# One transformer layer on eight cores: the last two token tiles as one job per step, part of their projection moved into the last attention pass, feature block outermost in the results

## The edit

Tiles 6 and 7 become one job at each of F, G and H. Their projection is split by the groups of heads: `f6` transposes and divides the first two groups of both tiles (eight of twelve heads), `O6` transposes the first 96 features back (evicted by ScalarE), and `V6` puts `h_all` (by a product with the unit matrix) and the first half of the projection into a bank, which stays open ("kept"). These three stand in the last pass. In TAIL, `F6` does the last group of both tiles, `G6` the other 96 features and `H6` adds the second half into the kept bank. The statistics and the norm of these tiles read that bank; ScalarE copies it to `h_all` (`last_copied`), and GpSimd's last bias addition waits for that. In Y the loop over the six feature blocks is now outside that over the two tiles. In PLAN two `d` are left out, and from the row behind `m22` on the places of `s`, `h`, `W3`, `W4`, `W5`, F, G, X and x jobs are others.

```diff
 s m22 h
-h s h s h h s h s
-I0 I1 s h s I2
-
-h I3 s h s s
-h h h s s h h
-h s h s W3 s
-F4 F5 s h h
-h h b0 s G4 G5 s H4 s H5 s
-l1 m42 h s s h s h h
-s
-I4 I5 X00 h x001 X01 X02 g0 h h X03 X04 h W4 x011 X05 g1 X10 X11 h X12 X13 X14 X15 x021 x031 d s h
-W5 s s
-x042 d h s
-h x102 s x122 h s h
+h s h s h h h s s h h I0
+
+I1 I2 s s h
+
+h s h s I3 h s h s h s
+h h s
+s F4 F5 s
+
+G4 s b0 h h s G5 s H4 s H5 s h l1 h s W3 s h m42 h s
+W4 s
+h I4 I5 g0 X00 h x001 X01 X02 g1 h X03 h x011 X04 x021 X05 X10 X11 h x031 X12
+X13 X14 X15 W5 h h s h x042 s x102
+s h
+h s x122 h s h
 s s
-x142 h h s h s a h b1 h h F6
+f6 x142 s h h O6 s h V6 s a h b1 h h F6
 """
 TAIL = """
-Y0 G6 F7 Y2 G7 H6 H7 d d l2 d m62 Y4 I6 I7 y0 y2 d X20 X21 y4 X22 X23 b2 X24 X25 g2 x202 x222 d d d x242 Y6 y6
+Y0 G6 Y2 H6 d d l2 d m62 Y4 I6 I7 y0 y2 d X20 X21 y4 X22 X23 b2 X24 X25 g2 x202 x222 d d d x242 Y6 y6
 """
...
+            def divide_last(kind):
+
+                dve.wait_ge(job_mm[kind], 1 if kind == "f" else LAST + 1)
+                n = 2 * H // 3 if kind == "f" else H // 3
+                here = slice(0, n) if kind == "f" else slice(H - n, H)
+                heads = bank((kind, (LAST,)))[:, 0:2 * n * 2 * D].rearrange("p (t h e) -> p t h e", t=2, e=2 * D)
+                sums = rsum[:, LAST:TB, here]
+                link(nc.vector.reciprocal(sums, heads[:, :, :, D]))
+                for t in range(2):
+                    last = tt(o_nat[:, LAST + t].rearrange("p (h d) -> p h d", d=D)[:, here], heads[:, t, :, 0:D],
+                              sums[:, t].unsqueeze(2).broadcast_to([P, n, D]), ALU.mult)
+                last.then_inc(job_out[kind], 1)
+
+            def last_stats():
+
+                dve.wait_ge(job_mm["H"], LAST + 1)
+                for t in range(LAST, TB):
+                    nc.vector.bn_stats(st2[:, t], bank(("H", (LAST,)))[:, (t - LAST) * C:(t - LAST + 1) * C]
+                                       ).then_inc(late_measured, 1)
...
+                if kind == "f" or kind == "F" and t == LAST:
+
+                    pe.wait_ge(heads_out, 4 * HG - (1 if kind == "f" else 0))
+                    groups = range(HG - 1) if kind == "f" else (HG - 1,)
+                    places = itertools.product(range(LAST, TB), groups)
+                    for n, (tile, g) in enumerate(places):
+                        last = turn(f32[:, n * P:(n + 1) * P], o_sb[:, g, tile * P:(tile + 1) * P], ident[:])
...
+                if kind == "V":
+
+                    last = mm(f32[:, 0:2 * C], ident[:], h_all[:, LAST:TB].rearrange("p t c -> p (t c)"),
+                              start=True, stop=False)
+                    pe.wait_ge(*out_of(("O", at)))
+                    for n in range(2):
+                        last = mm(f32[:, n * C:(n + 1) * C], oT[:, LAST + n, 0], wp[:, 0], start=False, stop=False)
+                if kind == "H" and t == LAST:
+                    pe.wait_ge(*out_of(("G", at)))
+                    for n in range(2):
+                        last = mm(f32[:, n * C:(n + 1) * C], oT[:, LAST + n, 1], wp[:, 1], start=False, stop=(n == 1))
...
                 if kind == "Y":
 
                     pe.wait_ge(job_out["W"], 6)
-                    for i in range(2):
-                        for j in range(HB):
-
-                            pe.wait_ge(*hidden_done(group_of(t), j))
+                    for j in range(HB):
+
+                        pe.wait_ge(*hidden_done(group_of(t), j))
+                        for i in range(2):
                             last = mm(f32[:, i * C:(i + 1) * C], hq[:, j, (t + i) * P:(t + i + 1) * P], w2T[:, j],
-                                      start=(j == 0), stop=(j == HB - 1))
+                                      start=(j == 0 and i == 0), stop=(j == HB - 1 and i == 1))
```

More of the change, by code:

```diff
@@ L11 @@
+import itertools
 from contextlib import ExitStack
@@ L135 @@
 s m22 h
-h s h s h h s h s
-I0 I1 s h s I2
-h I3 s h s s
-h h h s s h h
-h s h s W3 s
-F4 F5 s h h
-h h b0 s G4 G5 s H4 s H5 s
-l1 m42 h s s h s h h
-s
-I4 I5 X00 h x001 X01 X02 g0 h h X03 X04 h W4 x011 X05 g1 X10 X11 h X12 X13 X14 X15 x021 x031 d s h
-W5 s s
-x042 d h s
-h x102 s x122 h s h
+h s h s h h h s s h h I0
[9 more added lines that the diff above has]
+h s x122 h s h
 s s
-x142 h h s h s a h b1 h h F6
+f6 x142 s h h O6 s h V6 s a h b1 h h F6
 """
 TAIL = """
-Y0 G6 F7 Y2 G7 H6 H7 d d l2 d m62 Y4 I6 I7 y0 y2 d X20 X21 y4 X22 X23 b2 X24 X25 g2 x202 x222 d d d x242 Y6 y6
+Y0 G6 Y2 H6 d d l2 d m62 Y4 I6 I7 y0 y2 d X20 X21 y4 X22 X23 b2 X24 X25 g2 x202 x222 d d d x242 Y6 y6
 """
-PE_JOBS = "ABCDEFGHIXYW"
+PE_JOBS = "ABCDEFGHIXYWfOV"
+LAST = TB - 2
 DVE_LOW = (1, 3)
@@ L179 @@
 ALL_WORK = FIRST_WORK + WORK + LAST_WORK
-BY_ACT = {(k, t) for k in "AC" for t in range(TH)} | {("A", 4)} | {("D", 0), ("D", 2)} | {("G", 6), ("G", 7), ("I", 6)}
+BY_ACT = {(k, t) for k in "AC" for t in range(TH)} | {("A", 4)} | {("D", 0), ("D", 2)} | {("G", LAST), ("O", LAST), ("I", LAST)}
 def jobs():
-    found, turn = {}, 0
+    found, turn, kept = {}, 0, None
     for part, work in enumerate((FIRST_WORK, WORK, LAST_WORK)):
@@ L198, in jobs @@
                 found[kind, at] = 4
-            else:
+            elif (kind, at) == ("H", (LAST,)):
+                found[kind, at] = kept
+                kept = None
+            else:
+                if turn % banks == kept:
+                    turn += 1
                 found[kind, at] = turn % banks
+                if kind == "V":
+                    kept = turn % banks
                 turn += 1
@@ L326, in layer @@
         job_out = {k: sem(f"{k}_out") for k in PE_JOBS}
-        job_act = {k: sem(f"{k}_act") for k in "ACDGI"}
+        job_act = {k: sem(f"{k}_act") for k in "ACDGIO"}
+        last_normed, last_copied, last_divided = (sem(n) for n in ("last_normed", "last_copied", "last_divided"))
         def out_of(job):
@@ L333, in out_of @@
                 return job_out["B"], at[0] - TH + 1
+            if job == ("H", (LAST,)):
+                return last_copied, 1
             mine = [other for other in BANK if other[0] == kind and (other in BY_ACT_JOBS) == (job in BY_ACT_JOBS)]
@@ L355, in copies @@
                         bank(job, F16)[:, 0:H // 2 * P].rearrange("p (i n) -> p i n", n=P))
+            if kind in "OG" and t == LAST:
+                return (oT[:, LAST:TB, "OG".index(kind)],
+                        bank(job)[0:KC, 0:2 * P].rearrange("p (t n) -> p t n", t=2))
             if kind == "G":
@@ L516, in add_bias @@
                 pool.wait_ge(scales_loaded, 16 * 7)
+                if g == 2:
+                    pool.wait_ge(last_copied, 1)
                 hv = h_all[:, first:first + n]
@@ L557, in copy_out @@
             def copy_out(kind, t):
-                act.wait_ge(job_mm[kind], t + 1)
+                act.wait_ge(job_mm[kind], 1 if kind == "O" else t + 1)
                 dst, src = copies(kind, t)
@@ L618, in _ @@
                         gelu_out(at[0], j)
-                elif kind in "ACDGI" and (kind, at[0]) in BY_ACT:
+                elif kind == "m" and at[0] == LAST:
+                    act.wait_ge(last_normed, 1)
+                    nc.scalar.activation(h_all[:, LAST:TB].rearrange("p t c -> p (t c)"),
+                                         bank(("H", (LAST,)))[:, 0:2 * C], ACT.Copy).then_inc(last_copied, 1)
+                elif kind in "ACDGIO" and (kind, at[0]) in BY_ACT:
                     copy_out(kind, at[0])
@@ L825, in second_norm @@
                 for t in range(first, first + n):
-                    last = ts(xf[:, t], h_all[:, t], mv2[:, t, 0:1], ra2[:, t:t + 1], ALU.subtract, ALU.mult)
-                link(last)
+                    src = bank(("H", (LAST,)))[:, (t - LAST) * C:(t - LAST + 1) * C] if first == LAST else h_all[:, t]
+                    last = ts(xf[:, t], src, mv2[:, t, 0:1], ra2[:, t:t + 1], ALU.subtract, ALU.mult)
+                if first == LAST:
+                    last.then_inc(last_normed, 1)
+                    dve.wait_ge(last_normed, 1)
+                else:
+                    link(last)
                 tiles = xf[:, first:first + n]
@@ L904, in _ @@
                             "Y": scale_result, "y": add_result}
-                    if kind in does:
+                    if kind == "f" or kind == "F" and at[0] == LAST:
+                        divide_last(kind)
+                    elif kind == "H" and at[0] == LAST:
+                        last_stats()
+                    elif kind in does:
                         does[kind](at[0])
@@ L1018, in wait_for_bank @@
                 kind, at = job
+                if job == ("H", (LAST,)):
+                    return
                 before = job_before(job)
@@ L1068, in job @@
                         last = turn(bank((kind, at), F16)[:, i * P:(i + 1) * P], src, ident_h[:])
-                if kind == "F":
+                if kind == "f" or kind == "F" and t == LAST:
[4 more added lines that the diff above has]
```

(18 more changed lines are left out.)

## The program it belongs to

```python
h = token_table[x] + segm_table[mask] + positions            # (8, 1024, 192)
n = layernorm(h)                                             # over 192 features
q, k, v = split(n @ qkv_weight.T)                            # 12 heads of 16
q, k = layernorm(q) * 16 ** -0.5, layernorm(k)               # over the 16 of a head
a = softmax(q @ k.T) @ v                                     # 1024 x 1024 per head
h = h + a @ proj_weight.T
n = layernorm(h)
xq = round(clip(n / mean(alpha_a1), -8, 7))
x1 = gelu(xq @ quant(w1).T * alpha_w1 * mean(alpha_a1) + b1) # 768 hidden
hq = round(clip(clip(x1, -10, 10) / mean(alpha_a2), -8, 7))
h = h + hq @ quant(w2).T * alpha_w2 * mean(alpha_a2) + b2
```

## The kernel as it stood

| what | value |
|---|---|
| time, median of 3 runs | 182.23 us (181.95 to 183.29) |
| the profiled execution's own time | 182.41 us |
| its span, slowest core | 180.6 us (cores 177.9 to 180.6) |
| PE busy | 159.8 us, 89% of the span |
| ACT busy | 123.5 us, 68% |
| DVE busy | 104.4 us, 58% |
| exponentials (L581) | 96 of 1026 ns |
| score matmuls (L983) | 288, mean 311 ns |
| head matmuls (L1012) | 768, mean 387 ns |

### Profiler output for the unedited kernel

How to read it: one execution, slowest core, us unless ns; L and a number is a source line. 1 busy time by engine, 2 the same in 40 slices (tenths; PEclk the granted TensorE clock), 3 DMA queues, 4 the chain that set the end, 5 groups by cost and what they waited for, 6 DMA issues and landing times.

```text
span 180.6 us, 3859 instructions; the slowest of 8 cores (177.9 to 180.6 us)
## 1 busy us (share of the span) xinstructions
PE 159.8 (89%) x1534; PEld 83.8 (46%) x1534; DVE 104.4 (58%) x336; ACT 123.5 (68%) x160; POOL 39.0 (22%) x59
## 2 busy tenths in 40 slices
PE   0599999868999999997999999999998997989492
PEld 0558666523434534342343556334543343368481
DVE  5138369771233598968141537830466597847882
ACT  2002258497588579958999866999798999950190
POOL 6781002107500000258990000040002000000200
PEclk9999999999999999999999999999999999999758
DMA  3999480000000000000000000000000000000031
GB/s 28 190 159 164 147 195 17 4 0 0 4 0 2 4 0 0 4 2 5 0 4 0 0 4 0 4 0 4 0 0 4 0 4 2 0 0 4 0 131 44
DMA packets 3481, 5.08 MB, mean 28 GB/s; under 512 B 1052, under 2 KB 2600, under 8 KB 3464
## 3 DMA queue, kind: packets, MB, share of 16 engines
q1 hardware_dynamic: 2912, 4.04, 8.4%
q0 software_dynamic: 384, 0.79, 4.0%
q10 hardware_dynamic: 168, 0.01, 0.1%
HBM read 4.05 MB, written 0.79 MB: 27 GB/s over the span
## 4 chain that ended last, share of the span: by engine, by line
PE 69%; ACT 12%; DVE 9%; DMA 3%; issue 3%; POOL 2%; ACTq 1%; DVEq 0%
PE ps_o L1012 21%; PE ps_s L983 12%; ACT probs L581 8%; PE ps_j L1058 5%; PE ps_s L1058 3%; DMA gelu<-in_L_tok_segm_table 3%; PE ps_j L1068 3%; PE ps_j L1084 3%; PE ps_s L957 2%; PE ps_j L1110 2%; ACT gelu L591 2%; PE ps_j L1073 2%; PE ps_s L930 2%; PE ps_s L933 2%; PE ps_j L957 1%
## 5 line engine op out<-in xcount | busy, mean ns | idle before, releaser
L581 ACT ACTIVATE probs<-ps_s 128x1024 f32<-128x1024 f32 x96 | 92.0, 1026 | 16.6 <-PE ps_s L983 15.8
L1012 PE MATMUL ps_o<-probs,v_sb 128*32 128x256 f32 x768 | 55.3, 387 | 0.9 <-DVE o_sb L794 0.5
L983 PE MATMUL ps_s<-qT,kT 64*128 64x256 f16 (+1 forms) x288 | 35.3, 311 | 3.6 <-ACT probs L581 3.4
L1012 PEld LDWEIGHTS ps_o<-probs,v_sb 128*32 128x32 f32 x768 | 18.1, 108 | 22.6 <-issue 11.5
L983 PEld LDWEIGHTS ps_s<-qT,kT 64*128 64x128 f16 x288 | 9.7, 94 | 31.3 <-ACT probs L581 14.3
L518 POOL TENSOR_TENSOR h_all<-h_all,b_row 128x384 f32<-128x384 f32 (+1 forms) x3 | 3.8, 1270 | 71.4 <-DVE xq L830 71.4
L500 POOL TENSOR_TENSOR stack<-qk_n,stack 128x384 f16<-128x384 f32 x6 | 5.7, 958 | 44.0 <-DVE stack L757 28.1
L796 DVE COPY o_sb<-ps_o 128x256 f32<-128x256 f32 (+1 forms) x9 | 4.6, 512 | 9.4 <-PE ps_o L1012 9.4
L839 DVE TENSOR_SCALAR gelu<-gelu,ia,qlo 128x256 f32<-128x256 f32 (+1 forms) x18 | 7.6, 452 | 2.8 <-ACT gelu L591 2.7
L1068 PE MATMUL ps_j<-ident_h,stack 128*128 128x128 f16 x96 | 7.9, 220 | 1.4 <-DVE stack L763 0.8
L591 ACT ACTIVATE gelu<-ps_j,b_sb,s_sb 128x256 f32<-128x256 f32 (+1 forms) x15 | 8.4, 653 | 0.0
(11 more groups left out here) (169 smaller groups left out, 231.2 us busy)
## 6 DMA issues: line engine op xcount, KB each, us to landing
w_nat<-in_L_ffn_w SPq DMA_DIRECT2D x2, 576.0 KB, 10.0
hn<-in_positions SPq DMA_DIRECT2D x2, 384.0 KB
gelu<-in_L_ffn_alpha_a SPq DMA_DIRECT2D x1, 384.0 KB, 5.5
out<-h_all SPq DMA_DIRECT2D x1, 384.0 KB, 2.5
out<-h_all SPq DMA_DIRECT2D x2, 192.0 KB, 2.2
wqk_nat<-in_L_attn_qkv_weight SPq DMA_DIRECT2D x1, 288.0 KB, 6.3
wv<-in_values_weight_t SPq DMA_DIRECT2D x1, 144.0 KB
wp<-in_proj_weight_t SPq DMA_DIRECT2D x1, 144.0 KB, 10.3
```

Source lines behind the costliest of these rows:

```text
L581: nc.scalar.activation(probs[:, u % PROBS, 2 * pair:2 * pair + 2], ps_s[:, 2 * pair:2 * pair + 2], ACT.Exp, scale=SCORE_SCALE).then_inc(ex ...
L983: last = mm(to, kT[rows, head // 2, m * P:(m + 1) * P], qT[rows, head // 2, first:first + width], start=True, stop=True)
L1012: last = mm(ps_o[32 * j:32 * (j + 1), columns], v_sb[:, m, (GH * group + j) * VE:(GH * group + j) * VE + 2 * D], src, start=(n == 0 and ha ...
```

## Measured

New time over old: 0.9957, so close to no change.

The changed kernel took 181.52 us (median of 10 runs, 181.0 to 182.42), the one before 182.37 us beside it (181.56 to 183.29): ratio 0.9957 with a 95% interval of 0.9939 to 0.9976, or 0.8 us less. The profiled execution took 181.25 us, its slowest core 179.5 us.

A forecast was written before the change was run, and what follows sets the result against it. ScalarE and TensorE were taken as almost equally loaded where the change acts, with one TensorE-VectorE chain behind the last exponential. Terms -1.5 +1.8 -1.1 -0.2 made 1.0 us less: 181.2 us, range 179.3 to 183.2.

The forecast's parts named there:

- The chain behind the last exponential gets 1.5 us shorter: From last head copy to statistics: joined tiles and no attention addition, about 4.05 us instead of 5.6, giving back 1.5 us.
- The last exponential comes 1.7 to 1.9 us later: Last pass: some 2.5 us more TensorE work and a 0.38 us ScalarE eviction delay the last exponential 1.7 to 1.9 us.
- Two keep-busy blocks and the spread score steps give 1.1 us: Before the last exponential: two 0.64 us blocks vanish, one on the chain, and score steps spread between projection jobs; 1.1 us.
- The last feed-forward job gains nothing from its loop order: Tail: the keep-busy blocks ahead of the last feed-forward job decide its start, so its new loop order gains nothing.
- A shorter idle time of TensorE may keep the clock: Tail, at granted clock 0.50: shorter TensorE idle could keep it higher, at most 0.3 us on average, summed as 0.2.

## Afterwards

### Why the forecast was right in its outcome and wrong in some of its steps

The forecast was 1.0 us less and 0.8 us less was measured (ratio 0.9957, 0.9939 to 0.9976). The main cause is the new order of the list ahead of the last pass: with that alone, and the old jobs and the old loop, the kernel took 181.11 us beside 182.06 (ratio 0.9946, 0.9914 to 0.9977), and its stages, measured between events that all the kernels have, show 0.69 us less, where the whole change shows 0.66. Nearly all of that lies ahead of the last pass: in the 32 us up to the gelu table load ScalarE waited 4.34 us in all for TensorE before and 3.70 us in the new order. Its longest wait that the order changed, 1.09 us, stood behind four head steps in a row (1.93 us of TensorE), of which two are left at that place. The new jobs, which are most of the diff, and the new loop cancel each other: beside the kernel with the new order alone the jobs put 1.82 us on the stretch that ends with the last exponential, take 1.57 us off the way from there to the statistics, and put 0.19 us on the norm, 0.44 us in sum; the loop takes 0.41 us off the end. Without the new order jobs and loop took 182.89 us beside 182.20 (1.0046, 1.001 to 1.0083), once the bank that H6 adds into was kept from keep-busy blocks and Y.

- *The chain behind the last exponential gets 1.5 us shorter.* Right: 6.75 us from the last exponential to the statistics before, 5.27 after.
- *The last exponential comes 1.7 to 1.9 us later, as TensorE gets 2.5 us more in the pass.* Right in size: f6, O6 and V6 took TensorE 2.43 us, and the stretch grew from 11.22 to 13.13 us, 0.09 us of it by the new order. The forecast described it as ScalarE waiting for its last scores, and that wait is there (1.36 us). But it is a symptom. With V6's products behind the last score step the last exponential ended 1.47 us earlier and the statistics only 0.32 us earlier: TensorE has hardly a gap in either kernel, and its amount of work sets the end.
- *Two keep-busy blocks and the spread score steps give 1.1 us.* The score steps gave their part, the blocks did not, and the size was wrong: 0.86 us up to the table load ahead of the ten last exponentials, and 0.69 us in the kernel that has only the order. The step that failed is that a keep-busy block of 0.64 us on the chain is worth its length. With only the order new, the stretch of the ten last exponentials, in which one of them stood, was 11.31 us without it and 11.22 with it, as ScalarE's ten exponentials fill it. Of the 0.86 us, 0.73 came ahead of the gelu table load, where no keep-busy block was taken out. Where TensorE is the limit a block may cost something: with the joined and split jobs the stretch was 13.64 us in the old order with the block and 13.13 in the new one without, but there the order of the steps changed too, and no run parts the two.
- *The last feed-forward job gains nothing from its loop order, because the keep-busy blocks ahead decide its start.* Wrong for most cores. With the old loop put back alone, the stretch from norm to last scaling was 7.28 us instead of 6.87 on cores that kept the clock, and 7.60 to 7.87 instead of 7.31 to 7.47 where it fell. Y6 waits for its last feature block, and what stands behind that wait fell from 1.06 to 0.65 us. The forecast was read off one core, where the clock fell before the norm was done and the keep-busy blocks ran at the lower clock right up to Y6's start, 6.64 us behind the norm; the three cores of the same kernel that kept the clock show a wait of 0.90 us ahead of Y6 and one of 0.42 us inside it. For a core like the one it was read off the step holds: in two kernels with the new loop (V6 behind the last scores; nothing split) two cores each had Y6 start at 6.64 us, and their stretch was 7.83 to 7.86 us beside 7.88.
- *A shorter idle time of TensorE may keep the clock, at most 0.3 us, put in as 0.2.* Wrong: TensorE waited 2.4 us for the last norm in both kernels, and the granted clock fell to 0.5 behind it on five cores in each profiled execution; in the timed ones it was down on 58% of the cores and on 60% before. The fall is worth 0.6 us a core in the kernel before (7.84 to 7.88 against 7.28) and 0.4 to 0.6 us in the changed one.
- *Not foreseen:* the norm reads its two tiles from PSUM instead of `h_all`, and each takes VectorE 472 ns instead of 376; that is the 0.18 us. The tile's rows, before and after:

```profile
L826 DVE TENSOR_SCALAR o_nat<-h_all,mv,ra x2: 374/376/378, 167.7 to 168.0; 128x192 f32<-128x192 f32 x2
```
```profile
L870 DVE TENSOR_SCALAR o_nat<-ps_j,mv,ra x2: 467/472/476, 166.8 to 167.2; 128x192 f32<-128x192 f32 x2
```

The Trainium skill, "VectorE: DVE Perf Modes", section "Why PSUM operands drop a tier", says that VectorE's doubled mode 2×_2P needs both SBUF read ports while PSUM has one read port for it, so that with a PSUM operand an f32 operation runs at the plain rate. The trace agrees in direction: 96 ns more for 192 elements.

So the forecast came close partly by luck: a gain that was too large by 0.24 to 0.41 us, a clock gain that did not come (0.2), the norm (0.18) and 0.1 us more in the pass stood against a loop that gave 0.41 us and was forecast at nothing.

Splitting the joined jobs was a loss by itself. With f6, O6 and V6 behind the last head step instead of in the pass, the ten last exponentials and the way from them to the statistics together took 18.09 us, against 18.40 with the split and 17.97 with the old jobs; that kernel took 180.82 us beside 182.06 (0.9936, 0.9916 to 0.9956). Joining alone took next to nothing off either: 18.09 us is beside 18.15 us of the kernel with only the new order, and the norm that comes with it costs 0.18 us. These differences are read from the stages of one profiled execution each, on eight cores that agree within 0.1 us; the intervals of the timed ratios overlap with that of the whole change and do not part them.

### What to carry to other kernels

Work that is made ahead is only hidden if the engine that does it has room there. Where two engines are both nearly full, count the work on each over the whole stretch from the first moved job to the point where both ways meet; the wait of the one that shows it need not be the cost. Look at every core before saying what a job waits for: a core at another clock can hide the wait. And where jobs take buffers in turn, a job added or left out anywhere changes who waits for whom much later.

### What the runs showed of the hardware that was not expected

- Two keep-busy blocks more in the list made a kernel slower by more than 2 us through the rotation of banks: 185.24 us with the bank of H6 in the rotation (182.06 for the kernel before on the same chip), 182.89 with it left out (182.20). Part of it is the clock: the last stretch took 8.05 us where that stayed up, 8.95 to 9.97 where it fell, and 6.87 with the bank left out.
- On the slowest core of that kernel a keep-busy block (1.22 us) and Y4 (1.92 us) ran at the lower clock between norm and the next transposes. In the one with the bank left out the granted clock fell to 0.50 on six of eight cores as well, 0.9 to 1.5 us behind the norm's end, and the stretch was 6.87 us with the fall and without. What a fall costs hangs on when it comes: with the new loop the stretch was 7.83 to 7.86 us where the clock fell 0.2 us ahead of the norm's end (V6 moved, or nothing split), 7.31 to 7.47 where it fell 0.1 to 0.6 us behind it in the changed kernel, and 7.01 in the one case at 0.90 us (the kernel with V6 behind the last scores).
- TensorE's idle time up to the first transposes behind the norm is 2.4 us on every core of every kernel but the slow one, whether the clock falls there or not. Which cores it falls on changed between executions, though the stages ahead agree within 0.1 us, and how many changed between kernels: in the timed executions 76 of 80 cores with the new order alone, against 46 of 80 with the whole change. What decides it stays open.
- The stages repeat so well from core to core (11.22 us for the ten last exponentials before, on all eight cores) that differences of 0.1 us could be read, where ratios of timed runs carry intervals of 0.4 to 1.0%. What differs between cores is the time of the first mark (104.56 to 106.62 us before) and the clock in the tail.
